# First attention: four single score banks and a ring of three single banks for the maximum products

**Trace summary.** The page is one execution under the profiler, slowest core; times in us unless marked ns, Lnnn a source line. Parts: engine busy times, 40 slices in busy tenths (PEclk is TensorE's granted clock), DMA queues, the critical chain, the costliest instruction groups (busy, mean ns, idle before and its releaser), DMA issues. The chain is left out here.

```text
span 4462.0 us, 79474 instructions
## 1 busy us (share of the span) xinstructions
PE 3882.1 (87%) x22128; PEld 1864.4 (42%) x22128; DVE 2999.5 (67%) x5820; ACT 2297.8 (51%) x4267; POOL 1472.5 (33%) x1898
## 2 busy tenths in 40 slices
PE   7586888888888888877999699999999999999997
PEld 3274444444444444436777333333333333333326
DVE  7655666566556556515777688878777877787861
ACT  7631444444444444433333166766666666666772
POOL 1100555566656666553444111111111111111110
PEclk9797999999999999888999699999999999999999
DMA  4266010101011010004554512222222222222206
GB/s 142 98 237 248 15 55 6 53 8 53 16 46 53 6 55 6 5 12 144 170 170 156 106 31 44 46 42 44 45 44 45 44 45 44 45 44 45 44 6 230
DMA packets 267700, 306.02 MB, mean 69 GB/s; under 512 B 67450, under 2 KB 218106, under 8 KB 261114
## 3 DMA queue, kind: packets, MB, share of 16 engines
q1 hardware_dynamic: 267258, 300.78, 26.0%
HBM read 166.11 MB, written 125.83 MB: 65 GB/s over the span
## 5 line engine op out<-in xcount | busy, mean ns | idle before, releaser
L1532 ACT ACTIVATE attend_probs<-attend_score_ps 128x512 f32<-128x512 f32 (+3 forms) x2560 | 1204.6, 540 | 648.9 <-PE attend_score_ps L1487 639.3
L820 ACT ACTIVATE attend_probs<-attend_score_ps,attend_scale_u 128x512 f32<-128x512 f32 x1024 | 647.9, 684 | 855.9 <-PE attend_score_ps L741 820.5
L1576 DVE TENSOR_REDUCE attend_part<-attend_chunk_ps 128x1 f32<-128x512 f32 x1536 | 991.8, 682 | 87.7 <-PE attend_chunk_ps L1458 84.6
L846 POOL TENSOR_TENSOR attend_sum_p<-attend_sum_p,attend_probs 128x512 f32<-128x512 f32 x640 | 844.9, 1349 | 472.0 <-ACT attend_probs L820 472.0
L1458 PE MATMUL attend_chunk_ps<-attend_ks,attend_qs 96*128 96x512 bf16 (+3 forms) x2560 | 919.4, 366 | 71.0 <-DMA attend_v<-v 33.0
L1487 PE MATMUL attend_score_ps<-attend_qs,attend_ks 97*128 97x512 bf16 (+3 forms) x2560 | 895.6, 357 | 42.3 <-DMA attend_qs<-attend_row 16.7
L869 DVE TENSOR_REDUCE attend_part<-attend_item_ps 128x2 f32<-128x1024 f32 x512 | 624.3, 1224 | 362.4 <-PE attend_item_ps L752 362.3
L1560 POOL TENSOR_SCALAR_AFFINE_SELECT attend_probs<-attend_probs 128x128 f32<-128x128 f32 x1024 | 296.4, 292 | 1587.6 <-ACT attend_probs L1532 1562.2
L1581 DVE CUSTOM_DVE_ANT_0 attend_masked_out<-attend_chunk_ps,program_upper 128x128 f32<-128x128 f32 (+3 forms) x1024 | 491.0, 486 | 230.8 <-PE attend_chunk_ps L1458 209.2
L1470 PE MATMUL attend_pv_ps<-attend_probs,attend_v 128*32 128x512 f32 (+3 forms) x5120 | 611.1, 550 | 0.5 <-POOL attend_probs L1560 0.5
L1458 PEld LDWEIGHTS attend_chunk_ps<-attend_ks,attend_qs 96*128 96x128 bf16 x2560 | 250.6, 99 | 851.8 <-DVE attend_part L1576 401.3
(11 more groups left out here) (203 smaller groups left out, 4246.4 us busy)
## 6 DMA issues: line engine op xcount, KB each, us to landing
attend_v<-v SPq DMA_DIRECT2D x24, 1024.0 KB, 21.5
parts<-between_parts SPq DMA_DIRECT2D x96, 256.0 KB, 2.5
attend_qs<-parts SPq DMA_DIRECT2D x96, 256.0 KB, 8.2
attend_ks<-parts SPq DMA_DIRECT2D x96, 256.0 KB, 17.1
qk_hi<-project_hi SPq DMA_DIRECT2D x32, 512.0 KB, 4.2
qk_lo<-project_lo SPq DMA_DIRECT2D x32, 512.0 KB, 5.3
v<-between_vs SPq DMA_DIRECT2D x64, 256.0 KB, 3.7
recurrence_xin<-in_L_attn_x SPq DMA_DIRECT2D x16, 512.0 KB, 4.3
```

Of the source, the lines that this page charges most:

```text
L820: e.activation(probs[:, x % RING, w], score_ps[:, (x * W + w) % BANKS], ACT.Exp, scale=scale_u[:, s.side, w:w + 1]).then_inc(exp_done, 1)
L846: e.tensor_tensor(sum_p[:, s.slot, w], a, probs[:, x % RING, w], ALU.add).then_inc(added_p, 1)
L1532: e.activation(probs[:, x % RING, off:], score_ps[:, x % BANKS, off:], ACT.Exp, scale=DH1 ** -0.5).then_inc(exp_done, 1)
L1576: e.tensor_reduce(part[:, h, j, 1 + kc:2 + kc], src, AX.X, ALU.max).then_inc(chunk_read, 1)
```

**Starting point.**

| | us |
|---|---|
| median of 3 runs | 4475.99 |
| lowest, highest | 4457.39, 4476.67 |
| the profiled execution | 4464.12 |
| its span | 4462.0 |
| first and last maximum product of `attend0` (start) | 411.7, 1890.6 |
| first and last exponential of `attend0` (start) | 450.7, 1995.1 |
| mean granted TensorE clock, whole span | 0.941 |

**Reference program.**

```python
Qk = jnp.take_along_axis(Q, idx, axis=1) * g
Kk = jnp.take_along_axis(Kt, idx, axis=1) * g
Vk = jnp.take_along_axis(V, idx, axis=1) * g
scores = jnp.einsum('bksd,bktd->bkst', Qk, Kk) / jnp.sqrt(jnp.float32(dh))
attn = jax.nn.softmax(scores, axis=-1)
out = jnp.einsum('bkst,bktd->bksd', attn, Vk)
```

**Patch.** Score banks: four. Item banks: three single ones, each an item of its own. A maximum product of one head is an item, reduced by one DVE instruction (128x1 from 128x512 where it was 128x2 from 128x1024). The finish becomes three items: the sums, and two pairs of transposes of `u`; `normalise` becomes `invert` (reciprocal, factor) and two products, split by query groups and not by heads. Two heads' maximum products are still issued one behind the other; the wait of head 0 is raised by one item so that it covers that of head 1. Number of score and value matmuls, exponentials, adds and DMAs are as before. Cut to its core:

```diff
-    RING, BANKS = 8, 3
+    RING, BANKS, SLOTS = 8, 4, 3
...
             if far:
-                items.append(("chunk", x))
+                items += [("chunk", x, w) for w in range(W)]
             if mid and x == PEAK_AT:
-                items.append(("peak", x))
+                items.append(("peak", x, 0))
             if prev and x == FINISH_AT:
-                items.append(("finish", x))
+                items += [("sums", x, 0), ("turn", x, 0), ("turn", x, 1)]
...
-        score_ps, item_ps = pb("score_ps", [P, BANKS, BLOCK]), pb("item_ps", [P, 2, W, BLOCK])
+        score_ps, item_ps = pb("score_ps", [P, BANKS, BLOCK]), pb("item_ps", [P, SLOTS, BLOCK])
...
-            def chunk(s, x, number, slot):
+            def chunk(s, x, w, number, slot):
                 j, kc = x // QB, x % QB
-                if x == 0:
+                if x == 0 and w == 0:
                     e.wait_ge(unit_in[s.side], (s.uses + 1) * 16 * LOADS)
-                wait(e, item_read, number - 1)
-                for w in range(W):
-                    rows = slice(w * HALF, (w + 1) * HALF)
-                    mm = e.matmul(item_ps[:, slot, w], q_hi[rows, s.side, s.q * BLOCK + j * P:s.q * BLOCK + (j + 1) * P],
-                                  k_hi[rows, s.side, kc * BLOCK:(kc + 1) * BLOCK], start=True, stop=True)
-                mm.then_inc(item_ready, 1)
+                wait(e, item_read, number - (SLOTS - 1) + (1 - w))
+                rows = slice(w * HALF, (w + 1) * HALF)
+                e.matmul(item_ps[:, slot], q_hi[rows, s.side, s.q * BLOCK + j * P:s.q * BLOCK + (j + 1) * P],
+                         k_hi[rows, s.side, kc * BLOCK:(kc + 1) * BLOCK], start=True, stop=True).then_inc(item_ready, 1)
...
-            def finish(s, number, slot):
-
-                e.wait_ge(u_ready, s.t + 1)
+            def total_sums(s, number, slot):
+
                 e.wait_ge(summed, (s.t + 1) * W)
-                wait(e, item_read, number - 1)
+                wait(e, item_read, number - SLOTS + 1)
                 for w in range(W):
                     for j in range(S):
-                        e.matmul(item_ps[:, slot, 1, w * S + j:w * S + j + 1], sums[:, w, j * P:(j + 1) * P], ones[:],
-                                 start=True, stop=True)
-                for j in range(S):
-                    mm = e.transpose(item_ps[:, slot, 0, j * P:(j + 1) * P], u[:, j * P:(j + 1) * P], ident)
+                        mm = e.matmul(item_ps[:, slot, w * S + j:w * S + j + 1], sums[:, w, j * P:(j + 1) * P], ones[:],
+                                      start=True, stop=True)
+                mm.then_inc(item_ready, 1)
+
+            def turn(s, half, number, slot):
+                if half == 0:
+                    e.wait_ge(u_ready, s.t + 1)
+                wait(e, item_read, number - SLOTS + 1)
+                for i in range(S // 2):
+                    j = half * S // 2 + i
+                    mm = e.transpose(item_ps[:, slot, i * P:(i + 1) * P], u[:, j * P:(j + 1) * P], ident)
                 mm.then_inc(item_ready, 1)
...
-            def read(s, x, number, slot):
+            def read(s, x, w, number, slot):
                 e.wait_ge(item_ready, number + 1)
                 if x == 0:
                     wait(e, peaked, s.t)
-                e.tensor_reduce(part[:, :, x // QB, x % QB], item_ps[:, slot], AX.X, ALU.max).then_inc(item_read, 1)
+                e.tensor_reduce(part[:, w, x // QB, x % QB:x % QB + 1], item_ps[:, slot], AX.X, ALU.max).then_inc(item_read, 1)
```

More of the change, by code:

```diff
@@ L644, in items_at @@
         items = present(t) if isinstance(t, int) else ALL
-        for n, (kind, y) in enumerate(items):
+        for n, (kind, y, part) in enumerate(items):
             if y == x:
                 number = first_item(t) + n
-                slot = number % 2 if isinstance(t, int) else (sum(len(present(b)) for b in range(-2, 1)) + n) % 2
-                yield kind, number, slot
+                slot = (number if isinstance(t, int) else first_item(1) + n) % SLOTS
+                yield kind, part, number, slot
     def finish_number(t):
         items = present(t + 1) if isinstance(t, int) else ALL
-        return first_item(t + 1) + [kind for kind, _ in items].index("finish")
-    assert len(ALL) % 2 == 0
+        return first_item(t + 1) + items.index(("turn", FINISH_AT, 1))
+    assert len(ALL) % SLOTS == 0
     with ExitStack() as ctx:
@@ L702, in body @@
                 if mid is not None:
-                    for _, number, _ in (i for i in items_at(at, PEAK_AT) if i[0] == "peak"):
-                        e.wait_ge(item_read, number + 1)
+                    for kind, _, number, _ in items_at(at, PEAK_AT):
+                        if kind == "peak":
+                            e.wait_ge(item_read, number + 1)
                     for w in range(W):
@@ L788, in body @@
                     items = list(items_at(at, x))
-                    for kind, number, slot in items:
+                    for kind, w, number, slot in items:
                         if kind == "chunk":
-                            chunk(far, x, number, slot)
+                            chunk(far, x, w, number, slot)
                     if x in VALUES_AT:
@@ L796, in body @@
                                 pv(at(d), y)
-                    for kind, number, slot in items:
+                    for kind, half, number, slot in items:
                         if kind == "peak":
                             turn_peak(mid, number, slot)
-                        if kind == "finish":
-                            finish(prev, number, slot)
+                        if kind == "sums":
+                            total_sums(prev, number, slot)
+                        if kind == "turn":
+                            turn(prev, half, number, slot)
             pipelined(e, n_blocks, 2 * QB, body, ahead=2)
@@ L892, in total, with invert, normalise @@
                     e.tensor_tensor(sums[:, w], sum_v[:, s.slot, w], sum_p[:, s.slot, w], ALU.add).then_inc(summed, 1)
-            def normalise(s, number, slot):
+            def invert(s, number, slot):
                 e.wait_ge(item_ready, number + 1)
                 wait(e, item_read, number)
[L897 to L905, removed]
+                e.reciprocal(inv[:], item_ps[:, slot, 0:W * S].rearrange("p (w s) -> p s w", w=W)).then_inc(item_read, 1)
+                e.wait_ge(item_read, number + 1)
+                e.tensor_tensor(factor[:], inv[:], gate_u[:, s.side].unsqueeze(1).broadcast_to([P, S, W]), ALU.mult).then_inc(factored, 1)
+            def normalise(s, half, number, slot):
+                e.wait_ge(item_ready, number + 1)
+                if half == 0:
+                    e.wait_ge(factored, s.t + 1)
+                    wait(e, out_stored[s.slot], s.turn * 16)
+                js = slice(half * S // 2, (half + 1) * S // 2)
+                e.tensor_tensor(out[:, s.slot, js], item_ps[:, slot, 0:S // 2 * P].rearrange("p (s w d) -> p s w d", s=S // 2, w=W),
+                                factor[:, js].unsqueeze(3).broadcast_to([P, S // 2, W, DH0]), ALU.mult).then_inc(item_read, 1)
             def body(at):
@@ L915, in body @@
                 for x in range(KT):
-                    for kind, number, slot in items_at(at, x):
+                    for kind, part_, number, slot in items_at(at, x):
                         if kind == "chunk":
-                            read(far, x, number, slot)
+                            read(far, x, part_, number, slot)
                         if kind == "peak":
@@ L921, in body @@
                             wait(e, row_in[mid.slot], mid.turn * 16 * W)
-                            e.tensor_copy(row[:, mid.slot], item_ps[0:W * S, slot, 0, 0:P]).then_inc(item_read, 1)
-                        if kind == "finish":
-                            normalise(prev, number, slot)
+                            e.tensor_copy(row[:, mid.slot], item_ps[0:W * S, slot, 0:P]).then_inc(item_read, 1)
+                        if kind == "sums":
+                            invert(prev, number, slot)
+                        if kind == "turn":
+                            normalise(prev, part_, number, slot)
                     if cur is not None and x - 2 in by_vector:
```

6 lines of the change are left out of this document (3 added, 3 removed).

**Effect.** The kernel now needs 4.5% less time.

The changed kernel takes 4266.33 us (median of 4, 4259.48 to 4285.51) against 4476.33 us (median of 4): a ratio of 0.9546, 95% interval 0.9505 to 0.9588. The profiled execution took 4259.48 us, with a span of 4257.7 where it was 4462.0.

What follows compares the result with a forecast made beforehand. PE and ACT taking turns over three score banks bounds the stage. Gains of 193 us (29 blocks) and 28 (first and last two), less 14 (opening), make 207: 4464 - 207 = 4257 us, range 4175 to 4345.

Steps and rivals of the forecast that it cites:

- Four score banks: Scores: each waits for both exponentials two steps back, no longer for the first exponential of the step before.
- B and C: Stretches of steps 6 to 9 and 10 to 13: each falls to 5.40 us, gaining 2.40 and 2.10 a block.
- the exponentials' 2.63: Score banks: earliest start of a score behind the one two steps back, 2.63 us against PE's own 2.52.
- the ring: Item banks: a pair of maximum products waits for the previous pair's first read, 1.17 us from pair to pair.
- The late grant: Maximum products: after a late-met wait the next pair follows after 0.34, not 0.23; 0.16 us a stretch taken.
- D: Stretch of steps 14, 15, 0, 1: falls from 8.07 to 5.42 us, gaining 2.65 a block.
- A and the total: Steps 2 to 5: DVE's total (two adds) meets POOL's adds, values come at 8.0 us, losing 0.5 a block.
- Rival 1: Stretch A: the total slips free of POOL or the stall is covered, 52 us more gain, 4205 us; chance 0.22.
- The opening: Maximum products ahead of the first score: a pair every 1.58 us instead of 1.14, 14 us lost.
- Rival 2: Maximum products: head 0's matmul no longer runs beside head 1's, about 90 us less gain, 4350 us; chance 0.13.
- Rival 3: PE's clock: falls below a mean of 0.83, making the kernel slower than before; chance 0.04.
- Rival 4: Scores: something else holds them at 2.05 us a step, so no effect, 4464 us; chance 0.03.

Runs made afterwards that it cites:

- Experiment 1: The changed kernel with three score banks again, its three single item banks kept: 4495.92 us, ratio 1.0048 to the kernel before.
- Experiment 5: The changed kernel with DVE reducing only 256 of 512 columns of each maximum product: 4211.53 us, ratio 0.9412 to the kernel before.
- Experiment 6: The changed kernel with ACT taking exponentials of only 256 of 512 columns, the rest a constant: 4264.34 us, ratio 0.9545 to the kernel before.
- Experiment 3: The changed kernel with DVE's total behind the reads of step 4, not step 3: 4209.85 us, ratio 0.9404 to the kernel before.
- experiment 4: The changed kernel with POOL's adds of step 4 made to wait for DVE's total: 4236.39 us, ratio 0.9469 to the kernel before.
- Experiment 7: The changed kernel with head 0's maximum product waiting only for its own bank: 4254.99 us, ratio 0.9517 to the kernel before.

**Why the prediction was right, point by point.**

- **Four score banks: right.** The score no longer waits for the exponentials (6.2 us in all, 240.0 before). Experiment 1 undoes the banks alone and the gain is gone.
- **The pace of B and C: right in size, half right in cause.** Expected 5.40 with the late grant, measured 5.28 to 5.31, but for two B of 5.5 in the loop. I named the exponentials' 2.63 as the pace and the ring, at 1.17 a pair, as just below. Experiments 5 and 6 show the ring to be the nearer one in the loop. What I left out: a pair that was granted late lasts 0.50 and not 0.40, so DVE's read begins 0.1 later and the ring's turn is near 1.28. By the row of stretch C two reads take (5.21 - 0.68)/7 x 2 = 1.29, between the 1.20 and the 1.32 that the prediction weighs.
- **The late grant: there, but mis-sized twice.** The next pair comes 0.42 behind such a pair, not the 0.34 that I took. Yet the stretch is only 0.04 to 0.07 over the 5.24 without this term, where I had added 0.16: most of the delay falls into time in which the exponentials hold the next score back anyway.
- **D: 5.42 expected, 5.54 to 5.58 measured** in most blocks: 0.26 over a clear stretch where I gave the reduction of the maxima 0.02, some 7 us in all. Experiment 5, with half reads, has no such difference. Every fourth D takes 5.8 to 6.5; there DVE also copies the next unit's gates between steps 15 and 0, which I had not priced: some 4 us in all. The first of the two copies (DVE, then POOL, of the changed kernel) takes 0.48 us where the second takes 0.16, and ends when POOL's add ends, at 581.8:

```profile
581.31 0.48 DVE L922 COPY attend_scale_u<-attend_scale 128x2 f32<-128x2 f32 x1
581.71 0.16 DVE L924 COPY attend_gate_u<-attend_gate 128x2 f32<-128x2 f32 x1
```

```profile
579.22 2.55 POOL L853 TENSOR_TENSOR attend_sum_p<-attend_sum_p,attend_probs 128x512 f32<-128x512 f32 x2 [0.34 <-ACT attend_probs L827]
```

- **A and the total: right.** Values at 8.0 expected, 7.91 to 8.05 measured; total 3 against 2.85; the pair of step 5 stands 2.50 (2.8). Experiment 3 takes the total out of the way, experiment 4 takes POOL out of the total's way, each with the stretch it was expected to give. Rival 1 (the total slips free) did not happen, nor did half reads bring it about: there the total still took 2.38 at least.
- **The opening: right.** 1.58 a pair expected, 1.57 to 1.58 measured, first exponential at 464.6 against 450.7: 13.9 us, 14 expected. Experiment 7 gives 11.4 of it back.
- **The sum hides two errors that cancel,** and that it came so near is in part luck. The block from which I took the stretches, 47.62, is one of those written out ahead of the loop; its B of 7.80 is out of line even there (7.52 in the others at full clock), which the clear stretches, 0.12 shorter than forecast, make up for. The 16 blocks of the loop had steps of 1.96, not 2.05, and stretches of 7.23, 7.24, 7.24 and 7.85: 29.56 and not 30.89. There the change gains 29.56 - 24.2 = 5.3 a block, not 6.65, some 21 us less in all. Against it stands the clock: 0.96 over 1,400 us before is 56 us of full clock missing, 0.98 over 1,300 is 26 after; by this estimate up to 30 us came back where the sum had booked none (18 stood in the low end of the range). Rows from the loop were there to be read, and one block is no sample for 32.
- **Rival 2 (ring starves PE, 4350): no.** The pair lasts 0.50 at most, though experiment 7 shows some loss by the raised wait. **Rival 3 (the clock): no**, it rose. **Rival 4 (no effect): no**; PE's stands behind the exponentials went with the fourth bank and came back without it in experiment 1.

**What to carry to other kernels.**

Where two engines take turns over PSUM banks, write the turn as a sum (start to start of each, with the hand-over) for the banks before and after; the new pace is the largest of the turns, or a little more where two lie close (5.28 where 5.15 and 5.20 are left with one of them taken out), and here they lay so close that only experiments could tell which it was. When a pace changes, look at every pair of DVE and POOL instructions that both read SBUF and ask whether the gap in which one of them ran is still there: moving two adds behind one more read was worth 56 us, a quarter of the change itself. Read undisturbed blocks from every part of the stage, the loop and the blocks written out, before multiplying by their number.

**What the runs showed that I had not expected.**

In the kernel before, the same step is faster in the loop than in the blocks written out ahead of and behind it, at the full clock: exponentials begin 1.31 behind the score in the written-out blocks, and 1.22 in the loop:

```profile
1224.57 0.49 PE L741 MATMUL attend_score_ps<-attend_q_hi,attend_k_hi 64*128 64x512 f32 x2 [0.54 <-ACT attend_probs L820]
```

```profile
1225.79 1.26 ACT L820 ACTIVATE attend_probs<-attend_score_ps,attend_scale_u 128x512 f32<-128x512 f32 x2 [0.70 <-PE attend_score_ps L741]
```

The source is the same but for the values of waits (and a few addresses), which the loop takes from registers and the written-out blocks as constants. No run tells whether that is the cause. In the changed kernel the loop is no faster: B and C take 5.30 there and 5.28 outside it, A 8.04 and 7.92.

The second attention, the same code in every kernel, took 1773 to 1823 us in the profiles, with a granted clock of 0.95 to 0.97. Such swings, up to 50 us, come near the effect of a well-placed edit here (56); the stage's own marks (its first and last copy) tell an effect more sharply than the total.
